# Two MLP layers with fp32 products split in high and low parts: side work of POOL, VectorE and ScalarE put in another order

## The chip, the core and the metric

The kernel runs on one core of one Trainium2 chip. Its time is the device time of one execution in microseconds (us). The kernel before took 128.1 us, the median of 3 runs (127.71 to 128.27). TensorE does the matrix products, VectorE, ScalarE and POOL (GpSimd) the elementwise work, SyncE issues the loads and stores.

## The reference, cut to what matters

For each of 8 batch rows (256 positions, 128 features) two layers are added to x. Layer 0 picks one expert of 8 by the largest condition value; layer 1 mixes the two best experts and adds a shared one:

```python
up = x @ wu.T + bu; gate = x @ wg.T + bg        # H = 256, of expert argmax(cond)
x = x + (silu(up) * gate) @ wd.T + bd
def mlp(x, g, u, d):                             # I = 512
    return (gelu_tanh(x @ g) * (x @ u)) @ d
x = x + w0 * mlp(x, expert0) + w1 * mlp(x, expert1) + mlp(x, shared)   # w: top-2 softmax weights
```

## The kernel before, in words

**Products.** An fp32 number a is split as a_hi (rounded to the short form that TensorE takes at full rate, type fp32r) and a_lo = a - a_hi. A product is then three matmuls: hi by hi, lo by hi, hi by lo (`product3`, lines 740 to 746). In rows 0 and 1, layer 0 is done with unsplit fp32 matmuls (lines 760 to 788), so its splits start with row 2 (`AHEAD = 2`).

**Who splits.** ScalarE rounds (CAST): the weights of layer 0 (w0, line 443), of the experts of layer 1 (w1, lines 452 and 531), of the shared expert (line 536), x (line 431), x1, which is x after layer 0 (line 492), and the hidden values h (line 488). The remainders are subtractions: of weights and x on POOL (w0 line 339, shared line 345, w1 lines 351 and 357, x line 362, x1 line 383), of h on VectorE (line 679). In the first row VectorE also takes the second piece of shared (`rest_shared(1)`, line 583), x1 of row 0 (line 652) and x of row 2 (`rest_x`, line 672).

**Order.** Each row of layer 1 is 6 steps: two for shared (k = 0), two for expert 1 (k = 1), two for expert 2 (k = 2). In step s TensorE computes gate and up of step s + 2 (`up1`), then the down product of step s (`down1`); in step 1 it also does `up0`, in step 5 `down0`, both of layer 0 for row b + 2. Every engine runs its own list, written out by hand in `layer1` of its block, and waits on semaphores; nothing is reordered at run time. ScalarE does gelu of step s + 1 and rounds h of step s; VectorE multiplies gelu by up (`product`, lines 663 and 667) for step s + 1 and takes h_lo of step s. Between these stands the side work: residual sums (line 643), and the silu of layer 0 as tanh (ScalarE, line 468), sigmoid (POOL line 378, VectorE line 608 for row 2), silu (VectorE, line 616). The tables `W0_AT` and `W1_AT` (lines 62 and 64) say in which step ScalarE rounds, and POOL subtracts, each piece of w0 and w1.

**Waits.** `up0` of row 2 waits for w0's remainder, `x_first_lo` from `rest_x` and the residual (lines 792 to 797). `up1` waits for the split of its weights (lines 822 to 827) and for gelu and h_lo of earlier steps, which free its PSUM buffers. On SyncE's queue the load of expert 2 for row b + 2 waits for POOL's down remainder of row b (line 288), and the load of w0 for row b + 4 stands behind it.

Of the kernel before, what the change touches and what calls it, by code (L numbers as in the profile page):

```python
# [13 lines left out]
F32 = mybir.dt.float32  # L14
# [56 lines left out]
def program(nc, x_t, cond, w0_packed, w1_packed, shared_packed, out_t):  # L71
    ctx = ExitStack()
    with ctx:
# [257 lines left out]
        @block.gpsimd  # L331
        def _(pool):

            def rest_w0(b, n):

                lo, hi = W0_PIECES[n]
                cols = slice(*W0_SPLIT[n])
                pool.wait_ge(w0_hi_done, (b - AHEAD) * 2 + n + 1)
                nc.gpsimd.tensor_tensor(w0_lo[:, cols], raw0(b)[:, lo:hi], w0_hi[:, cols].bitcast(F32),
                                        ALU.subtract).then_inc(w0_lo_done, 1)  # L340

            def rest_shared(n):
                lo, hi = SHARED_PIECES[n]
                pool.wait_ge(shared_hi_done[n], 1)
                nc.gpsimd.tensor_tensor(w1_lo[0][:, lo:hi], w1_raw[0][0][:, lo:hi], w1_hi[0][:, lo:hi].bitcast(F32),
                                        ALU.subtract).then_inc(shared_split[n], 1)

            def rest_w1(k, n, pieces, odd):
                lo, hi = W1_PIECES[n]
                pool.wait_ge(w1_hi_done, pieces)  # L350
                nc.gpsimd.tensor_tensor(w1_lo[k][:, lo:hi], w1_raw[k][odd][:, lo:hi], w1_hi[k][:, lo:hi].bitcast(F32),  # L351
                                        ALU.subtract).then_inc(w1_split[k][n], 1)

            def rest_w1_first(n):
                lo, hi = W1_FIRST[n]
                pool.wait_ge(w1_hi_first[n], 1)
                nc.gpsimd.tensor_tensor(w1_lo[1][:, lo:hi], w1_raw[1][0][:, lo:hi], w1_hi[1][:, lo:hi].bitcast(F32),
                                        ALU.subtract).then_inc(w1_first_split, 1)

            def rest_x(b):  # L360
                pool.wait_ge(x_hi_done, b - AHEAD + 1)
                nc.gpsimd.tensor_tensor(row(x_lo, b), row(x, b), row(x_hi, b).bitcast(F32),
                                        ALU.subtract).then_inc(x_lo_done, 1)

            def halve_bias(b):

                pool.wait_ge(w0_loaded[b % W0_RING], b // W0_RING * 16 + 16)
                if b > AHEAD:
                    pool.wait_ge(x1_done, b)
                nc.gpsimd.tensor_scalar(half_bup0[:, :], raw0(b)[:, BIAS0:BIAS0 + C0], 0.5, None,  # L370
                                        ALU.mult).then_inc(bias0_ready, 1)

            def sigmoid(b):

                pool.wait_ge(tanh0_done, b)
                if b > AHEAD:
                    pool.wait_ge(silu0_done, b - 1)
                nc.gpsimd.tensor_scalar(sigmoid0[:, :], tanh0[:, :], 0.5, 0.5, ALU.mult, ALU.add
                                        ).then_inc(sigmoid0_done, 1)

            def rest_x1(b):
                pool.wait_ge(x1_hi_done, b + 1)
                nc.gpsimd.tensor_tensor(row(x1_lo, b), row(x1, b), row(x1_hi, b).bitcast(F32),
                                        ALU.subtract).then_inc(x1_lo_done, 1)

            def layer1(b, odd, first=False, with0=True, last=False, residual=True):

                pieces = b * len(W1_AT) + len(W1_AT) - 1
                for s in range(STEPS):
                    if first and s == 1:  # L390
                        rest_w1(*W1_AT[0][:2], pieces, 0)
                    elif s in W1_AT and not (first and s == 0):
                        k, n, ahead = W1_AT[s]
                        if not ahead or not last:
                            rest_w1(k, n, pieces + sorted(W1_AT).index(s), (odd + ahead) % 2)
                    if s in W0_AT and with0 and not (first and s == 0):
                        rest_w0(b + AHEAD, W0_AT[s])
                    if s == BIAS_AT and with0 and not first:
                        halve_bias(b + AHEAD)
                    if s == X_LO_AT and residual:  # L400
                        rest_x1(b + 1)
                    if s == SIGMOID_AT and with0 and not first:
                        sigmoid(b + AHEAD)
                    if s == X_AT and b + AHEAD + 1 < B:
                        rest_x(b + AHEAD + 1)

            rest_shared(0)
            halve_bias(1)
            pool.wait_ge(shared_split[1], 1)
            sigmoid(1)  # L410
            rest_w1_first(0)
            rest_shared(2)
            rest_w1_first(1)
            halve_bias(AHEAD)
            rest_w0(AHEAD, 0)
            rest_w1(2, 0, 1, 0)
            rest_w1(1, 1, 2, 0)
            layer1(0, 0, first=True)
            for b in range(1, B):
                layer1(b, b % 2, with0=b + AHEAD < B, last=b == B - 1, residual=b < B - 1)  # L420
# [3 lines left out]
        def _(act):  # L424
# [38 lines left out]
            def half_tanh(b):  # L463

                act.wait_ge(bias0_ready, b)
                act.wait_ge(up0_ready, b)
                for c in range(C0):
                    ins = nc.scalar.activation(chunk(tanh0, c), up0_at(b, c), ACT.Tanh,
                                               bias=half_bup0[:, c:c + 1], scale=0.5)
                ins.then_inc(tanh0_done, 1)  # L470
# [62 lines left out]
            def round_shared(n):  # L533
                lo, hi = SHARED_PIECES[n]
                act.wait_ge(shared_loaded[n], 16)
                nc.scalar.copy(w1_hi[0][:, lo:hi], w1_raw[0][0][:, lo:hi]).then_inc(shared_hi_done[n], 1)
# [7 lines left out]
            silu(0)  # L544
            nc.scalar.activation(table_out[:, 1:2], table_in[:, :], ACT.Gelu_apprx_tanh)
            round_shared(1)
            half_tanh(1)
            round_w1_first(0)
            round_shared(2)
            gelu(0, 0)  # L550
            round_w1_first(1)
# [6 lines left out]
        def _(dve):  # L558
# [15 lines left out]
            for b in range(B - 1):  # L574
# [1 line left out]
            step(nc.vector.max(top_v[:, B - 1, :], cond_sb[:, B - 1, :]))  # L576
            nc.vector.tensor_tensor(top_d[:, :, :], top_v[:, :, :], top_v[:, :, 0:1].to_broadcast([P, B, E]),
                                    ALU.subtract).then_inc(top_d_done, 1)

            def rest_shared(n):  # L580
                lo, hi = SHARED_PIECES[n]
                dve.wait_ge(shared_hi_done[n], 1)
                nc.vector.tensor_tensor(w1_lo[0][:, lo:hi], w1_raw[0][0][:, lo:hi], w1_hi[0][:, lo:hi].bitcast(F32),
                                        ALU.subtract).then_inc(shared_split[n], 1)

            def softmax_sum():
                dve.wait_ge(top_e_done, 1)
# [98 lines left out]
            def layer1(b, odd, first=False, residual=True, with0=True, last=False):  # L686

                for s in range(STEPS):
                    if last and s == STEPS - 2:
                        rest_h(b * STEPS + s, s)  # L690
                        product(b * STEPS + s + 1, b, s + 1, HALF)
                    elif last and s == STEPS - 1:
                        rest_h(b * STEPS + s, s, HALF)
                    elif first and s in (0, SILU_AT):
                        rest_h(b * STEPS + s, s)
                        product(b * STEPS + s + 1, b, s + 1)
                    else:
                        if s < STEPS - 1:
                            product(b * STEPS + s + 1, b, s + 1)
                        else:  # L700
                            product((b + 1) * STEPS, b + 1, 0)
                        rest_h(b * STEPS + s, s)
                    if first and s == 0:
                        rest_x(AHEAD)
                    if s == 0 and not first:
                        residual1(b - 1)
                    if residual:
                        if s == (X_HI_AT if first else RESIDUAL_AT):
                            residual0(b + 1)
                    if first and s == TANH_AT:  # L710
                        sigmoid(AHEAD)
                        silu(AHEAD)
                    if with0:
                        if s == SILU_AT and not first:
                            silu(b + AHEAD)
                        if s == PRODUCT_AT:
                            product0(b + AHEAD)
                        if s == REST_AT:
                            rest_h0(b + AHEAD)
# [5 lines left out]
            residual0(0)  # L725
            round_x1(0)
            rest_x1(0)
            rest_shared(1)
            silu(1)
            product(0, 0, 0)  # L730
            product0(1)
# [214 lines left out]
```

## Time and profile before

| what | value |
|---|---|
| profiled execution, span of its instructions | 128.25 us, 126.4 us |
| busy TensorE, weight loads | 121.7 us (96%), 116.7 us (92%) |
| busy VectorE, ScalarE, POOL | 90.2, 100.5, 87.1 us |
| mean granted TensorE clock | 0.999 |
| line 351, POOL, 1024 and 512 columns | 2.41 and 1.31 us each |
| line 370, POOL, half_bup | median 0.215 us, longest 0.395 |
| line 663, VectorE, product with the mixing weight | 0.754 us |
| line 616, VectorE, silu of one row | 0.88 us for two |
| issue of w1's first piece | at 6.15 us |
| loads of w1 (768 KB), of w0 (386.5 KB) to landing | 4.8, 5.6 us |

The span runs from the first to the last instruction. A weight load (PEld) precedes each matmul and overlaps the one before; when TensorE has to wait for a semaphore, the weight load behind the wait starts late. A row of VectorE, ScalarE or POOL gives the start and the length of one operation; the next one of the same engine may start shortly before the end of the one in front.

### The profile page before, as it was taken

What the parts mean: (1) busy time and instruction counts of PE and PEld (TensorE: products, weight loads), DVE (VectorE), ACT (ScalarE), POOL (GpSimd) and SP (SyncE); (2) the same over time, 40 slices, a digit from 0 to 9 for tenths busy, and PEclk for the clock granted to TensorE, in tenths of its full rate; (3) what the DMA queues carried; (4) which work ended last, traced back from release to release, by engine and by line L of the source; (5) the groups of instructions that cost most, each with busy time, mean ns of one, the idle gap of its engine ahead of it and who ended that gap; (6) DMA issues with size and microseconds to landing.
All of it is one profiled execution on the core that took longest, in us unless ns stands there. A gap on an engine that the chain in (4) does not pass through costs nothing.

```text
span 126.4 us, 2834 instructions
## 1 busy us (share of the span) xinstructions
PE 121.7 (96%) x1008; PEld 116.7 (92%) x1008; DVE 90.2 (71%) x176; ACT 100.5 (80%) x187; POOL 87.1 (69%) x76
## 2 busy tenths in 40 slices
PE   7969999999999999999999999999999999999991
PEld 2259999999999999999999999999999999999991
DVE  1375895997729974798739974698639975758591
ACT  4388999998679977998779977998769966985660
POOL 0121999999977995699587995699566971597000
PEclk9999999999999999999999999999999999999999
DMA  3789998495495029700783029300780010001001
GB/s 89 209 253 342 424 418 352 134 309 198 132 339 196 0 71 341 258 0 0 265 278 127 0 48 350 150 0 5 243 296 0 5 44 3 0 0 42 5 0 42
DMA packets 5934, 18.85 MB, mean 149 GB/s; under 512 B 800, under 2 KB 1952, under 8 KB 5920
## 3 DMA queue, kind: packets, MB, share of 16 engines
q1 hardware_dynamic: 5776, 18.41, 41.5%
q10 hardware_dynamic: 144, 0.26, 0.8%
q8 instruction: 8, 0.13, 0.5%
q14 instruction: 6, 0.05, 0.1%
HBM read 17.62 MB, written 1.05 MB: 148 GB/s over the span
## 4 chain that ended last, share of the span: by engine, by line
PE 91%; DMA 4%; DVE 1%; ACT 1%; SPq 1%; issue 1%; ACTq 0%
PE up_ps L742 11%; PE up_ps L746 11%; PE up_ps L743 11%; PE gate_ps L746 10%; PE gate_ps L742 10%; PE gate_ps L743 10%; PE out_ps L746 9%; PE out_ps L742 9%; PE out_ps L743 9%; DMA w_raw<-w 3%; PE up_ps L765 1%; DMA route_sb<-cond 1%; PE out_ps L786 1%; PE up_ps L786 1%; PE gate_ps L774 1%; ACT silu L460 1%
## 5 line engine op out<-in xcount | busy, mean ns | idle before, releaser
L351 POOL TENSOR_TENSOR w_lo<-w_raw,w_hi 128x512 fp32r<-128x512 f32 (+1 forms) x31 | 56.5, 1844 | 10.4 <-ACT w_hi L452 10.2
L663 DVE SCALAR_TENSOR_TENSOR up_ps<-gelu_h,mix,up_ps 128x512 f32<-128x512 f32 x31 | 23.4, 754 | 23.4 <-PE up_ps L746 22.4
L481 ACT ACTIVATE gelu_h<-gate_ps 128x512 f32<-128x512 f32 (+1 forms) x49 | 28.9, 592 | 10.3 <-PE gate_ps L746 10.1
L742 PE MATMUL up_ps<-x_hi,w_hi 128*128 128x256 f32 x107 | 29.6, 277 | 0.0
L743 PE MATMUL gate_ps<-x_hi,w_lo 128*128 128x256 f32 x107 | 29.5, 276 | 0.0
L746 PE MATMUL gate_ps<-x_lo,w_hi 128*128 128x256 f32 x107 | 29.5, 276 | 0.0
L742 PE MATMUL gate_ps<-x_hi,w_hi 128*128 128x256 f32 x107 | 29.5, 276 | 0.0
L743 PE MATMUL up_ps<-x_hi,w_lo 128*128 128x256 f32 x107 | 29.5, 276 | 0.0
L746 PE MATMUL up_ps<-x_lo,w_hi 128*128 128x256 f32 x107 | 29.5, 276 | 0.0
L679 DVE TENSOR_TENSOR h_lo<-up_ps,h_hi 128x512 fp32r<-128x512 f32 x42 | 28.7, 684 | 0.1
L452 ACT CAST w_hi<-w_raw 128x512 fp32r<-128x512 f32 (+1 forms) x31 | 26.0, 841 | 2.1 <-PE out_ps L746 2.1
L488 ACT CAST h_hi<-up_ps 128x512 fp32r<-128x512 f32 x42 | 24.5, 583 | 0.5 <-DVE up_ps L663 0.4
L746 PE MATMUL out_ps<-h_lo,w_hi 128*128 128x256 f32 x86 | 23.9, 278 | 0.0
L743 PE MATMUL out_ps<-h_hi,w_lo 128*128 128x256 f32 x86 | 23.7, 276 | 0.0
L742 PE MATMUL out_ps<-h_hi,w_hi 128*128 128x256 f32 x86 | 23.7, 276 | 0.0
L742 PEld LDWEIGHTS up_ps<-x_hi,w_hi 128*128 128x128 f32 x107 | 20.1, 188 | 0.1
L743 PEld LDWEIGHTS up_ps<-x_hi,w_lo 128*128 128x128 f32 x107 | 20.1, 188 | 0.0
L746 PEld LDWEIGHTS up_ps<-x_lo,w_hi 128*128 128x128 f32 x107 | 20.1, 188 | 0.0
L746 PEld LDWEIGHTS gate_ps<-x_lo,w_hi 128*128 128x128 f32 x107 | 20.1, 188 | 0.0
L742 PEld LDWEIGHTS gate_ps<-x_hi,w_hi 128*128 128x128 f32 x107 | 20.1, 188 | 0.0
L743 PEld LDWEIGHTS gate_ps<-x_hi,w_lo 128*128 128x128 f32 x107 | 20.1, 188 | 0.0
L746 PEld LDWEIGHTS out_ps<-h_lo,w_hi 128*128 128x128 f32 x86 | 16.1, 188 | 0.1
(100 smaller groups left out, 196.0 us busy)
## 6 DMA issues: line engine op xcount, KB each, us to landing
w_raw<-w SPq DMA_DIRECT2D x15, 768.0 KB, 4.8
w_raw<-w SPq DMA_DIRECT2D x7, 386.5 KB, 5.6
out_t<-x SPq DMA_DIRECT2D x8, 128.0 KB, 4.3
w_raw<-shared SPq DMA_DIRECT2D x3, 256.0 KB, 5.0
w_raw<-w SPq DMA_DIRECT2D x1, 512.0 KB, 6.4
x<-x_t SPq DMA_DIRECT2D x1, 512.0 KB, 7.9
w_raw<-w SPq DMA_DIRECT2D x1, 258.5 KB, 3.3
x<-x_t ACTq DMA_DIRECT2D x1, 256.0 KB, 2.8
```

What stands on the lines that cost most here:

```text
L351: nc.gpsimd.tensor_tensor(w1_lo[k][:, lo:hi], w1_raw[k][odd][:, lo:hi], w1_hi[k][:, lo:hi].bitcast(F32), ALU.subtract).then_inc(w1_split[k ...
L452: nc.scalar.copy(w1_hi[k][:, lo:hi], w1_raw[k][odd][:, lo:hi]).then_inc(w1_hi_done, 1)
L460: nc.scalar.activation(chunk(silu0[b], c), up0_at(b, c), ACT.Silu, bias=bias0(b, c)).then_inc(silu0_first, 1)
L481: nc.scalar.activation(gelu_h[s % H_RING][:, cols], gate1_ps[s % GATE_RING][:, cols], ACT.Gelu_apprx_tanh).then_inc(gelu_done, 1)
L488: nc.scalar.copy(h_hi[slot(n)][:, cols], h_at(s, parts)[:, cols]).then_inc(h_hi_done, 1)
L663: ins = nc.vector.scalar_tensor_tensor(h_at(s, parts)[:, cols], gelu_h[r][:, cols], mix[:, bass.ds(b * TOP_K + k - 1, 1)], up, ALU.mult, A ...
L679: nc.vector.tensor_tensor(h_lo[r][:, cols], h_at(s, parts)[:, cols], h_hi[r][:, cols].bitcast(F32), ALU.subtract).then_inc(h_lo_done, 1)
L742: nc.tensor.matmul(out, w_hi, m_hi, start=start, stop=False)
L743: nc.tensor.matmul(out, w_lo, m_hi, start=False, stop=False)
L746: return nc.tensor.matmul(out, w_hi, m_lo, start=False, stop=stop)
L765: last = nc.tensor.matmul(up0_at(b, c), raw0(b)[:, cols], row(x, b), start=True, stop=True)
L786: last = nc.tensor.matmul(out0_at(b), raw0(b)[:, cols], chunk(h0_at(b), c), start=c == 0, stop=c == C0 - 1)
```

## The change

Four edits. POOL does the piece of w0 before the piece of w1 where both stand in one step. That is step 0 of rows 1 to 5. The second remainder of shared goes from VectorE to POOL, where a bare wait stood. ScalarE rounds w1's first piece before the tanh of row 1. VectorE, in row 0, does the x remainder of row 2 in step 1 behind the residual (it was in step 0), and the silu of row 2 in step 3 (it was in step 2).

```diff
@@ POOL, layer1
                     if first and s == 1:
                         rest_w1(*W1_AT[0][:2], pieces, 0)
-                    elif s in W1_AT and not (first and s == 0):
+                    if s in W0_AT and with0 and not (first and s == 0):
+                        rest_w0(b + AHEAD, W0_AT[s])
+                    if s in W1_AT and not (first and s < 2):
...
-                    if s in W0_AT and with0 and not (first and s == 0):
-                        rest_w0(b + AHEAD, W0_AT[s])
@@ POOL, before the rows
             halve_bias(1)
-            pool.wait_ge(shared_split[1], 1)
+            rest_shared(1)
             sigmoid(1)
@@ ScalarE, before the rows
             round_shared(1)
+            round_w1_first(0)
             half_tanh(1)
-            round_w1_first(0)
@@ VectorE, layer1
-                    if first and s == 0:
-                        rest_x(AHEAD)
...
+                    if first and s == X_HI_AT:
+                        rest_x(AHEAD)
                     if first and s == TANH_AT:
                         sigmoid(AHEAD)
-                        silu(AHEAD)
                     if with0:
-                        if s == SILU_AT and not first:
+                        if s == SILU_AT:
                             silu(b + AHEAD)
@@ VectorE, before the rows (and its own rest_shared is gone)
-            rest_shared(1)
             silu(1)
```

The order of POOL's instructions, the difference in row 1 from the last x remainder of row 0 on; L351 are pieces of w1, L339 of w0:

```order
 L362 TENSOR_TENSOR x_lo<-x,x_hi 128x256
 L351 TENSOR_TENSOR w_lo<-w_raw_1,w_hi 128x1024 x2
-L351 TENSOR_TENSOR w_lo<-w_raw_1,w_hi 128x512 x2
+L351 TENSOR_TENSOR w_lo<-w_raw_1,w_hi 128x512
 L339 TENSOR_TENSOR w_lo<-w_raw,w_hi 128x512
+L351 TENSOR_TENSOR w_lo<-w_raw_1,w_hi 128x512
 L370 TENSOR_SCALAR half_bup<-w_raw 128x2
 L339 TENSOR_TENSOR w_lo<-w_raw,w_hi 128x256
```

The 512-column piece of w0 has passed one 512-column piece of w1; it repeats in rows 2 to 5.

ScalarE's instructions at the start, the difference; L536 rounds shared, L531 the first pieces of w1, L468 is the tanh:

```order
 L545 ACTIVATE table_out<-table_in 128x1
 L536 CAST w_hi<-w_raw_0 128x512
+L531 CAST w_hi<-w_raw_0 128x512
 L468 ACTIVATE tanh<-up_ps,half_bup 128x256 x2
-L531 CAST w_hi<-w_raw_0 128x512
 L536 CAST w_hi<-w_raw_0 128x512
 L481 ACTIVATE gelu_h_0<-gate_ps 128x512
```

The tanh now stands behind a rounding that waits for a load of its own.

VectorE's instructions in row 0, steps 0 to 3, before; L667 and L663 are products, L679 h_lo, L643 the residual:

```order
L667 TENSOR_TENSOR up_ps<-gelu_h_1,up_ps 128x512
L672 TENSOR_TENSOR x_lo<-x,x_hi 128x256
L663 SCALAR_TENSOR_TENSOR up_ps<-gelu_h_2,mix,up_ps 128x512
L679 TENSOR_TENSOR h_lo<-up_ps,h_hi 128x512
L643 SCALAR_TENSOR_TENSOR x<-up_ps,w_raw,x 128x256
L663 SCALAR_TENSOR_TENSOR up_ps<-gelu_h_0,mix,up_ps 128x512
L679 TENSOR_TENSOR h_lo<-up_ps,h_hi 128x512
L608 TENSOR_SCALAR sigmoid<-tanh 128x512
L616 SCALAR_TENSOR_TENSOR silu_0<-up_ps,w_raw,sigmoid 128x256 x2
L679 TENSOR_TENSOR h_lo_apart<-up_ps,h_hi_apart 128x512
L663 SCALAR_TENSOR_TENSOR up_ps<-gelu_h_1,mix,up_ps 128x512
L663 SCALAR_TENSOR_TENSOR up_ps<-gelu_h_2,mix,up_ps 128x512
```

The same stretch now; L661 and L657 are the products, L673 h_lo, L637 the residual, L666 the x remainder, L610 the silu:

```order
L661 TENSOR_TENSOR up_ps<-gelu_h_1,up_ps 128x512
L657 SCALAR_TENSOR_TENSOR up_ps<-gelu_h_2,mix,up_ps 128x512
L673 TENSOR_TENSOR h_lo<-up_ps,h_hi 128x512
L637 SCALAR_TENSOR_TENSOR x<-up_ps,w_raw,x 128x256
L666 TENSOR_TENSOR x_lo<-x,x_hi 128x256
L657 SCALAR_TENSOR_TENSOR up_ps<-gelu_h_0,mix,up_ps 128x512
L673 TENSOR_TENSOR h_lo<-up_ps,h_hi 128x512
L602 TENSOR_SCALAR sigmoid<-tanh 128x512
L673 TENSOR_TENSOR h_lo_apart<-up_ps,h_hi_apart 128x512
L657 SCALAR_TENSOR_TENSOR up_ps<-gelu_h_1,mix,up_ps 128x512
L610 SCALAR_TENSOR_TENSOR silu_0<-up_ps,w_raw,sigmoid 128x256 x2
L657 SCALAR_TENSOR_TENSOR up_ps<-gelu_h_2,mix,up_ps 128x512
```

The x remainder has passed one product, one h_lo and one residual; the silu has passed one h_lo and one product.

## Rows read from the trace of the kernel before

**Rows 1.** The page: the chain that ended last, by engine.
```profile
PE 91%; DMA 4%; DVE 1%; ACT 1%; SPq 1%; issue 1%; ACTq 0%
```

**Rows 2.** Timeline, weight loads around 34 us. Columns: start us, length us, engine, line, operation.
```profile
33.73 0.19 PEld L746 LDWEIGHTS out_ps<-h_lo,w_hi 128*128 128x128 f32 x1
...
34.05 0.19 PEld L742 LDWEIGHTS up_ps<-x_hi,w_hi 128*128 128x128 f32 x1
```

**Rows 3.** Timeline, POOL, the remainder of w0 of row 3.
```profile
32.70 1.29 POOL L339 TENSOR_TENSOR w_lo<-w_raw,w_hi 128x512 fp32r<-128x512 f32 x1
```

**Rows 4.** Timeline, POOL in row 0.
```profile
12.35 0.63 POOL L378 TENSOR_SCALAR sigmoid<-tanh 128x512 f32<-128x512 f32 x1 [2.45 <-DVE w_lo L583]
...
12.93 1.31 POOL L357 TENSOR_TENSOR w_lo<-w_raw,w_hi 128x512 fp32r<-128x512 f32 x1
...
18.30 2.42 POOL L351 TENSOR_TENSOR w_lo<-w_raw,w_hi 128x1024 fp32r<-128x1024 f32 x1
```

**Rows 5.** Timeline, weight loads in row 0 that open a wait.
```profile
12.27 0.19 PEld L756 LDWEIGHTS gate_ps<-x_lo,w_hi 128*128 128x128 f32 x1
...
14.54 0.19 PEld L742 LDWEIGHTS gate_ps<-x_hi,w_hi 128*128 128x128 f32 x1
...
19.52 0.19 PEld L742 LDWEIGHTS up_ps<-x_hi,w_hi 128*128 128x128 f32 x1
...
20.88 0.19 PEld L742 LDWEIGHTS gate_ps<-x_hi,w_hi 128*128 128x128 f32 x1
...
26.36 0.19 PEld L742 LDWEIGHTS out_ps<-h_hi,w_hi 128*128 128x128 f32 x1
```

**Rows 6.** Timeline, VectorE in row 0.
```profile
13.01 0.88 DVE L616 SCALAR_TENSOR_TENSOR silu<-up_ps,w_raw,sigmoid 128x256 f32<-128x256 f32 x2 [0.74 <-POOL sigmoid L378]
...
15.89 0.69 DVE L667 TENSOR_TENSOR up_ps<-gelu_h,up_ps 128x512 f32<-128x512 f32 x1
...
17.60 0.68 DVE L679 TENSOR_TENSOR h_lo<-up_ps,h_hi 128x512 fp32r<-128x512 f32 x1
...
18.20 0.47 DVE L643 SCALAR_TENSOR_TENSOR x<-up_ps,w_raw,x 128x256 f32<-128x256 f32 x1
...
25.28 0.69 DVE L679 TENSOR_TENSOR h_lo<-up_ps,h_hi 128x512 fp32r<-128x512 f32 x1
```

**Rows 7.** Timeline, VectorE, operations on two SBUF tiles.
```profile
6.43 0.69 DVE L593 TENSOR_TENSOR rw<-top_e,row_b 128x16 f32<-128x16 f32 x1
...
7.60 0.17 DVE L600 TENSOR_TENSOR rw_n<-rw,row_b 128x16 f32<-128x16 f32 x1
...
11.23 0.43 DVE L652 TENSOR_TENSOR x_lo<-x,x_hi 128x256 fp32r<-128x256 f32 x1
...
16.48 0.54 DVE L672 TENSOR_TENSOR x_lo<-x,x_hi 128x256 fp32r<-128x256 f32 x1
```

**Rows 8.** Timeline, POOL beside them.
```profile
5.83 1.26 POOL L345 TENSOR_TENSOR w_lo<-w_raw,w_hi 128x512 fp32r<-128x512 f32 x1 [5.40 <-ACT w_hi L536]
...
15.45 1.30 POOL L357 TENSOR_TENSOR w_lo<-w_raw,w_hi 128x512 fp32r<-128x512 f32 x1
...
16.70 0.40 POOL L370 TENSOR_SCALAR half_bup<-w_raw 128x2 f32<-128x2 f32 x1
```

**Rows 9.** Timeline, ScalarE in row 0.
```profile
10.54 0.62 ACT L536 CAST w_hi<-w_raw 128x512 fp32r<-128x512 f32 x1 [0.45 <-DMA w_raw<-shared]
...
11.31 0.84 ACT L468 ACTIVATE tanh<-up_ps,half_bup 128x256 f32<-128x256 f32 x2
...
16.61 0.59 ACT L488 CAST h_hi<-up_ps 128x512 fp32r<-128x512 f32 x1
...
17.09 1.05 ACT L452 CAST w_hi<-w_raw 128x1024 fp32r<-128x1024 f32 x1
...
22.37 0.58 ACT L488 CAST h_hi_apart<-up_ps 128x512 fp32r<-128x512 f32 x1
```

**Rows 10.** DMA issues between 6.1 and 6.2 us: KB each, us from issue to landing.
```profile
w_raw<-w SPq DMA_DIRECT2D x1, 256.0 KB, 5.1
```

More of the change, by code:

```diff
@@ L578, in _ @@
                                     ALU.subtract).then_inc(top_d_done, 1)
[L580 to L584, printed above, removed]
             def softmax_sum():
```

## The prediction

> **What bounds the kernel now.** I read the chain that ended last first: 91% of it is matmuls [rows 1]. The weight loads show how dense they are: from 12 us on one starts every 0.11 us, and I found one real hole, behind out_ps at 33.73: the next is due at 33.84 and starts at 34.05 [rows 2]. It opens up0 of row 3 and waits for the remainder of w0's first part, which POOL ends at 32.70 + 1.29 = 33.99 [rows 3]; 0.06 us later TensorE goes on. So at most 0.2 us can be won, and all else is a question of slack. I therefore compared, for row 0, when each operand is ready with when TensorE's weight load asks for it.
>
> Small slacks of before, each counting the 0.06 us of a semaphore: the remainder of w1's first piece is ready at 12.93 + 1.31 = 14.24, asked for at 14.54; the 1024-column remainder of expert 2 is ready at 18.30 + 2.42 = 20.72, asked for at 20.88: slack 0.10 [rows 4, 5]. h_lo of step 4 is ready at 25.28 + 0.69 = 25.97, asked for at 26.36: slack 0.33 [rows 5, 6].
>
> **A lock that the change leans on.** VectorE's first product of two SBUF tiles, rw, takes 0.69 us, and its twin rw_n 0.17 [rows 7]. It starts at 6.43 inside POOL's remainder of 5.83 to 7.09 [rows 8] and ends at 7.12: it did its 0.17 us only from 6.95, when POOL was nearly through. So VectorE was blocked whole, until 0.14 us before POOL's end. The x_lo remainders say the same: L652 takes 0.43 with POOL waiting, L672 takes 0.54 with its first 0.11 us under POOL's L357, which ends at 16.75, and POOL's next op, half_bup, takes 0.40 where its median is 0.215 (the table of the profile) [rows 7, 8]. Only VectorE's ops on two SBUF tiles, and its copies and scalings in SBUF, show it; those that read PSUM do not.
>
> The Trainium skill, "SBUF — State Buffer", section "Who interferes with whom", states this as an exclusive lock: who issues first keeps the shared ports for the whole instruction. By that rule a 256-column remainder that meets a 1024-column one can cost over 2 us, where a rule of shared bandwidth would cost a few tenths. The trace agrees with the lock (0.69 against 0.17 us).
>
> **The change, part by part.**
>
> 1. POOL takes w0 ahead of w1 in step 0 of rows 1 to 5. w0's part of row 3 would end one 1.25 us op earlier, at about 32.75 plus the delay from below, and is asked for at 33.84: the hole goes, -0.20 us. w1's down part of expert 2 comes 1.3 us later, and POOL may wait some 0.4 us more for ScalarE, which rounds w0 second. Its user is step 4 of the same row, some 9 us on. Behind that wait stand two loads on SyncE's queue for each row (expert 2 of row b+2, w0 of row b+4). They shift by 1.3 to 1.7 us; they land in 4.8 and 5.6 us (table) and are used more than a row, some 14 us, later. Cost 0, price if that cover were gone: 1.3 us a row.
>
> 2. shared's second remainder on POOL, w1's first rounding ahead of the tanh. ScalarE ends shared's rounding at 10.54 + 0.62 = 11.16 [rows 9]; w1's piece, issued at 6.15, lands 5.1 later, at 11.25 [rows 10]. Its rounding takes 0.62 and the two tanh 0.84 [rows 9], so the tanh end by 12.71 instead of 12.15, and a POOL wait adds 0.09: 12.80. POOL's remainder starts at 11.16 + 0.08 = 11.24, one hundredth behind VectorE's x1_lo, which starts at 11.23 and takes 0.43 [rows 7]. If VectorE holds the ports, POOL loses about 0.3 us and ends near 12.85: shared's piece is asked for about 13.2, so it holds. POOL's sigmoid thus starts at 12.80 instead of 12.35 [rows 4], and w1's first remainder ends at 12.80 + 0.58 + 1.30 = 14.68, ready 14.74 against 14.54: +0.20. Bounds: 12.50 for POOL's end with no collision and tanh at once (+0.05 at the matmuls), and a landing later by the 0.56 us that the runs of before spread over (+0.7). VectorE loses a 0.69 us remainder, but it had waited for this sigmoid anyway: its gain is 0.
>
> 3. VectorE, row 0. silu(1) goes from 13.01 to 13.45. The ops behind it follow each other about 0.09 us before the end of the one in front (17.60 + 0.68 gives 18.20 [rows 6]), and lose one short wait: product 1 goes from 15.89 to 16.23, ends at 16.92, and ScalarE's rounding of h 1 starts at t = 16.96 where it was at 16.61 [rows 6, 9]. On ScalarE the 1024 rounding follows 0.48 later and takes 1.05 [rows 9], and POOL can start its 1024 remainder at t + 1.61 = 18.57. On VectorE h_lo 1 starts at t + 0.62, residual0 0.60 later and the moved x_lo of row 2 0.40 after that: t + 1.62 = 18.58. **These two meet within 0.02 us**, and they hang on the same t, so a shift upstream doesn't part them. x_lo used to run at 16.48, between two POOL ops. I take VectorE first: the recorded start of an op that follows another lies before the other's end, so its reads may well come first. Then x_lo is ready at 19.07, asked for at 19.52 [rows 5]: cost 0. POOL loses about 0.35 us, as in part 2, and ends at 18.57 + 2.42 + 0.35 = 21.34, ready 21.40 against 20.88: TensorE is then +0.52 in all. The low end is +0.2 (no blocking), the high end the first rival.
>
> 4. silu(2) behind product 4. Rounding 3 on ScalarE waits for TensorE (+0.52), so h_lo 3 can start at 22.37 + 0.58 + 0.52 + 0.04 = 23.51 [rows 9]. Each next op starts 0.09 before the end of the one in front: product 4 +0.60, silu +0.67, product 5 +0.79, h_lo 4 +0.67: 26.24, end 26.93, ready 26.99 against 26.36 + 0.52 = 26.88: +0.1. What was 0.33 of slack has paid for most of the 0.79 us of silu. Bounds 0 and +0.5. Behind it down0, asked for some 0.6 us after its operand before, holds.
>
> Later rows keep their order on VectorE and ScalarE. A hole is never made good, since TensorE has no other idle time after it. Sum: -0.20 + 0.20 + 0.32 + 0.10 = +0.4 us. The profiled execution took 128.25 us with a span of 126.4; it would be about 126.8 and 128.65. It lies 0.15 above the median of 128.1, so on the median's scale: **128.5 us**, with its own range 128.1 to 128.9.
>
> **The rivals.** Under 0.5% (0.64 us) a measurement of this kernel can't be told from no change.
>
> *POOL first at 18.57* (slower). For it: the tie above, and that VectorE has one more path (product 2 behind gelu 2) by which it may be 0.05 us late. Against it: the reads of a running pipeline. It decides as soon as x_lo of row 2 starts behind POOL's 1024-column op. x_lo is then held to 18.57 + 2.42 - 0.14 = 20.85, ends at 21.28, and up0 of row 2 starts at 21.34 instead of 19.52: +1.8. The later slacks of POOL are covered by that, silu's +0.1 stays, the -0.20 too: +1.7, 129.8 us. By the Trainium skill's rule, whoever issues first keeps the ports, which is this case; the rows don't say who issues first.
>
> *POOL first at 11.24.* If shared's piece lands a few hundredths sooner, x1_lo of row 0 is held to 12.37, ends at 12.80, and TensorE, which asks at 12.27 [rows 5], waits 0.6. Much of part 2 hides in it; parts 3 and 4 leave about 0.25: 0.6 + 0.25 - 0.2 = +0.65, 128.75 us.
>
> *Only the hole goes.* If the landings are earlier than in this execution, so that POOL is less late, and both ties go well, nothing is left but -0.20: 127.9 us. Against it: w1's landing at 11.25 and the tanh behind it. A gain of 0.5% has no place in this trace, as the matmuls have no more holes.
>
> **How the numbers follow.** Forecast 0.40, POOL first at 18.57 0.37, POOL first at 11.24 0.10, only the hole 0.13. Slower by over 0.5%: all 0.37, half of 0.10 and 0.11 of the forecast's (its upper tail past 128.74): 0.53. Faster: 0.05, from the last case with the spread of the runs. Same: 0.42. The range has to reach both clusters: 127.8 to 130.0 us.
>
> **What would show it.** Right: the wait before up0 of row 3 is gone; POOL's sigmoid of row 1 starts near 12.8; a weight load due at 14.54 is 0.2 late and the one due at 20.88 about 0.5; x_lo of row 2 takes 0.43. First rival: x_lo of row 2 takes over 2 us, and up0 of row 2 starts near 21.3. Second: x1_lo of row 0 takes over 1 us. Wrong altogether: holes in later rows, where I expect none, or a start before 12 us that has changed.

## The result, and the profile after

The changed kernel took 130.38 us, the median of 4 runs (129.68 to 130.87), against 127.99 us before (4 runs, 127.71 to 128.27): a ratio of 1.018, with a 95% interval of 1.013 to 1.024. It is slower, by 2.4 us, and lies outside the predicted range (127.8 to 130.0). The first rival, POOL first at 18.57, is what happened; its 129.8 us was still 0.6 short.

The page of the changed kernel, engines and the chain that ended last; both answer to [rows 1]:

```profile
span 128.5 us, 2834 instructions
...
PE 121.7 (95%) x1008; PEld 117.4 (91%) x1008; DVE 91.6 (71%) x175; ACT 100.7 (78%) x187; POOL 88.4 (69%) x77
...
PE 91%; DMA 3%; issue 2%; DVE 1%; ACT 1%; SPq 1%; ACTq 0%
```

TensorE's busy time is the same 121.7 us; the span is 2.1 longer and "issue" has grown from 1% to 2%: TensorE waited more. Its weight loads (start us, length us) show where:

```profile
14.19 0.19 PEld L738 LDWEIGHTS up_ps<-x_lo,w_hi 128*128 128x128 f32 x1
14.47 0.19 PEld L734 LDWEIGHTS gate_ps<-x_hi,w_hi 128*128 128x128 f32 x1
...
19.40 0.19 PEld L738 LDWEIGHTS out_ps<-h_lo,w_hi 128*128 128x128 f32 x1
21.04 0.19 PEld L734 LDWEIGHTS up_ps<-x_hi,w_hi 128*128 128x128 f32 x1 [1.45 <-issue]
...
27.77 0.19 PEld L738 LDWEIGHTS up_ps<-x_lo,w_hi 128*128 128x128 f32 x1
28.08 0.19 PEld L734 LDWEIGHTS out_ps<-h_hi,w_hi 128*128 128x128 f32 x1
```

With 0.11 us as the usual step these are holes of 0.17, 1.53 and 0.20 us. The hole of [rows 2] before up0 of row 3 is gone. The long one is up0 of row 2, asked for at 19.52 in [rows 5]. VectorE's timeline names its cause:

```profile
16.72 0.75 DVE L657 SCALAR_TENSOR_TENSOR up_ps<-gelu_h,mix,up_ps 128x512 f32<-128x512 f32 x1
17.38 0.68 DVE L673 TENSOR_TENSOR h_lo<-up_ps,h_hi 128x512 fp32r<-128x512 f32 x1
17.98 0.48 DVE L637 SCALAR_TENSOR_TENSOR x<-up_ps,w_raw,x 128x256 f32<-128x256 f32 x1
18.38 2.60 DVE L666 TENSOR_TENSOR x_lo<-x,x_hi 128x256 fp32r<-128x256 f32 x1
```

The x remainder, which took 0.54 us in [rows 7], takes 2.60. POOL and ScalarE beside it:

```profile
18.30 2.39 POOL L351 TENSOR_TENSOR w_lo<-w_raw,w_hi 128x1024 fp32r<-128x1024 f32 x1
```

```profile
16.02 0.60 ACT L481 ACTIVATE gelu_h<-gate_ps 128x512 f32<-128x512 f32 x1
16.68 0.59 ACT L488 CAST h_hi<-up_ps 128x512 fp32r<-128x512 f32 x1
17.17 1.57 ACT L452 CAST w_hi<-w_raw 128x1024 fp32r<-128x1024 f32 x2
```

POOL started its 1024-column piece at 18.30, VectorE came 0.08 us later and could do its own work only when POOL was done: 18.38 + 2.60 = 20.98, and 0.06 us later TensorE goes on.

One more loss has no hole. Counted over the same 6 us, the weight loads of before and after (us, busy, count, TensorE's granted clock, DMA share, GB/s), before:

```profile
36.00:42.00 6.00, 6.00 (x55) 1.00 0.55 200
```

and after:

```profile
36.00:42.00 6.00, 6.00 (x53) 1.00 0.64 221
```

At a granted clock of 1.00 in both, TensorE takes fewer weight loads in the same time: from start to start 0.118 us each instead of 0.113. This lasts from 28.1 to 46.3 us. Laid side by side, load by load, the changed kernel stands like this against before (with an earlier start, from a load that landed sooner): -0.24 at 12 us, -0.02 at 17, +1.52 at 23, +1.78 at 30, and +2.15 from 46 to the end, where the -0.20 of row 3's hole is already in. The stretch alone is worth 0.63 us: 2.15 + 0.20 less the 1.52 before the wait at 28.08 and the 0.20 of that wait.

### The profile page after: what moved, and what is told of

Read it like the earlier page. It is cut to its first block, busy times and chain, and to the rows that moved or that the text cites. A ratio compares the mean times of both kernels' runs of the same rounds, so it can differ in the third digit from the quotient of the medians.

```text
span 128.5 us, 2834 instructions
## 1 busy us (share of the span) xinstructions
PE 121.7 (95%) x1008; PEld 117.4 (91%) x1008; DVE 91.6 (71%) x175; ACT 100.7 (78%) x187; POOL 88.4 (69%) x77
## 4 chain that ended last, share of the span: by engine, by line
PE 91%; DMA 3%; issue 2%; DVE 1%; ACT 1%; SPq 1%; ACTq 0%
PE up_ps L734 11%; PE up_ps L735 11%; PE up_ps L738 11%; PE gate_ps L734 10%; PE gate_ps L735 10%; PE gate_ps L738 10%; PE out_ps L738 9%; PE out_ps L734 9%; PE out_ps L735 9%; DMA w_raw<-w 2%; PE up_ps L757 1%; DMA route_sb<-cond 1%; PE out_ps L778 1%; PE gate_ps L766 1%; PE up_ps L778 1%
## 5 line engine op out<-in xcount | busy, mean ns | idle before, releaser
L351 POOL TENSOR_TENSOR w_lo<-w_raw,w_hi 128x512 fp32r<-128x512 f32 (+1 forms) x31 | 56.4, 1843 | 10.3 <-ACT w_hi L452 10.2
L657 DVE SCALAR_TENSOR_TENSOR up_ps<-gelu_h,mix,up_ps 128x512 f32<-128x512 f32 x31 | 23.3, 753 | 22.4 <-PE up_ps L738 22.3
L481 ACT ACTIVATE gelu_h<-gate_ps 128x512 f32<-128x512 f32 (+1 forms) x49 | 28.8, 590 | 10.9 <-PE gate_ps L738 10.4
L673 DVE TENSOR_TENSOR h_lo<-up_ps,h_hi 128x512 fp32r<-128x512 f32 x42 | 28.7, 684 | 0.1
L339 POOL TENSOR_TENSOR w_lo<-w_raw,w_hi 128x512 fp32r<-128x512 f32 (+1 forms) x12 | 12.3, 1028 | 8.1 <-ACT w_hi L443 8.1
```

Of the source, the lines that this page charges most:

```text
L481: nc.scalar.activation(gelu_h[s % H_RING][:, cols], gate1_ps[s % GATE_RING][:, cols], ACT.Gelu_apprx_tanh).then_inc(gelu_done, 1)
L657: ins = nc.vector.scalar_tensor_tensor(h_at(s, parts)[:, cols], gelu_h[r][:, cols], mix[:, bass.ds(b * TOP_K + k - 1, 1)], up, ALU.mult, A ...
L673: nc.vector.tensor_tensor(h_lo[r][:, cols], h_at(s, parts)[:, cols], h_hi[r][:, cols].bitcast(F32), ALU.subtract).then_inc(h_lo_done, 1)
```

## The experiments

Three theories. **Lock**: POOL's 1024-column instruction keeps VectorE's two-tile operation out for its whole length. **Place**: the x remainder is simply too late in its new step. **Stretch**: the wait before the down product of step 4 sets off the slow weight loads ("the stretch" from here on), and the silu in its new place makes that wait. Ratios are against before, in runs on the same chip.

**1. The x remainder back in step 0** (e1).

```diff
+                    if first and s == 0:
+                        rest_x(AHEAD)
-                    if first and s == X_HI_AT:
-                        rest_x(AHEAD)
```

> The changed kernel with one edit undone: the x remainder of row 2 stands in step 0 again. Theory (POOL's 1024-column remainder locks VectorE out of SBUF's shared ports): x_lo takes 0.43 to 0.55 us instead of 2.60, the 1.53 us hole before up0 of row 2 is gone. What then stays of the change: product 2 and h_lo 1 are 0.4 us later, silu still sits before product 5, so the wait for h_lo 4 stays (0.2 us or more), and with it perhaps the slower run of weight loads (0.118 instead of 0.113 us each). Time 128.3 to 128.9 us. Rival (the x remainder is late because of its place alone, any operation there would be): the same time, but then the experiment with the 1024 columns cut in two must not help.

Measured: 128.88 us, ratio 1.0054 (1.0023 to 1.0084). The x remainder takes 0.42 us and the long hole is gone. The wait before the down product of step 4 (0.20 us at 26.55) stays, and so does the stretch, from there to 45.0. This profile fell into the second rival of the prediction, at the start. VectorE and POOL, 10.4 to 11.2 us:

```profile
10.65 1.28 POOL L345 TENSOR_TENSOR w_lo<-w_raw,w_hi 128x512 fp32r<-128x512 f32 x1 [1.08 <-ACT w_hi L536]
10.81 1.40 DVE L646 TENSOR_TENSOR x_lo<-x,x_hi 128x256 fp32r<-128x256 f32 x1
```

Here POOL's remainder of shared was first, x_lo of row 0 took 1.40 us instead of 0.43, and TensorE waited 0.42 at 12.26. In the profile of the changed kernel it was VectorE at 11.00 and POOL at 11.13. The order of these two changes from execution to execution.

**2. The x remainder in step 1, alone in the kernel before** (e2).

```diff
-                    if first and s == 0:
-                        rest_x(AHEAD)
...
+                    if first and s == X_HI_AT:
+                        rest_x(AHEAD)
```

> The kernel before with one edit alone: the x remainder of row 2 in step 1. Lock theory: VectorE reaches it at about 18.2 us (17.14 + 0.67 for the product, +0.60, +0.40) or up to 18.6 if h is rounded late; POOL's 1024-column remainder starts at 18.3. If VectorE comes first, x_lo takes 0.43 and the time is 127.9 to 128.3; if second, x_lo takes over 2 us, up0 of row 2 starts at 21.0 instead of 19.5 and the time is 129.4 to 130. Product 1 now is followed by product 2 without the remainder between, which frees 0.46 us, so the tie is as close as in the changed kernel. Rival (no lock, shared bandwidth): x_lo under 0.9 us in either case, no hole.

Measured: median 129.14 us over 10 runs, ratio 1.0051 (1.0012 to 1.0090), and they stand in two groups: five from 128.11 to 128.36, five from 129.13 to 129.52. The profile is one of the upper group (129.15). VectorE and POOL in it:

```profile
17.82 2.56 DVE L672 TENSOR_TENSOR x_lo<-x,x_hi 128x256 fp32r<-128x256 f32 x1
```

```profile
17.71 2.38 POOL L351 TENSOR_TENSOR w_lo<-w_raw,w_hi 128x1024 fp32r<-128x1024 f32 x1
```

0.11 us behind POOL costs 2.1 us on VectorE and a hole of 1.42 on TensorE. The two groups, 1 us apart, are what a tie would leave; that the lower group is the one where VectorE came first is inferred, no profile fell in it.

**3. POOL's 1024 columns as two instructions of 512** (e8).

```diff
-            rest_w1(2, 0, 1, 0)
+            pool.wait_ge(w1_hi_done, 1)
+            for at in (0, DOWN1 // 2):
+                cols = slice(at, at + DOWN1 // 2)
+                ins = nc.gpsimd.tensor_tensor(w1_lo[2][:, cols], ...)
+            ins.then_inc(w1_split[2][0], 1)
```

> The changed kernel, with POOL's first 1024-column remainder of expert 2 (row 0) done as two instructions of 512 columns. Lock theory, held for one whole instruction: VectorE's x_lo, which comes 0.08 us behind the start of the first, gets the ports at its end, 1.15 us after its start, and ends some 0.4 us later: it takes 1.4 to 1.6 us instead of 2.60 and is ready at about 19.9; the hole before up0 of row 2 shrinks from 1.53 to 0.4 to 0.5 us. POOL loses 0.2 to 0.4 us. Time 129.0 to 129.5. Rival (VectorE is slowed by something else, or the lock is released only when POOL has nothing queued): x_lo still takes 2.5 us or more and the time stays at 130.3.

Measured: 128.97 us, ratio 1.0053 (1.0006 to 1.0099). VectorE:

```profile
18.80 1.48 DVE L671 TENSOR_TENSOR x_lo<-x,x_hi 128x256 fp32r<-128x256 f32 x1
```

POOL's first half:

```profile
18.69 1.30 POOL L419 TENSOR_TENSOR w_lo<-w_raw,w_hi 128x512 fp32r<-128x512 f32 x1 [0.30 <-ACT w_hi L457]
```

VectorE came 0.11 us behind it. x_lo now takes 1.48 us instead of 2.60, the hole before up0 of row 2 shrinks from 1.53 to 0.34, and nothing on VectorE was moved. So the length of one POOL instruction sets the wait: Lock holds, and Place as the only cause falls. The profiled execution was the slowest of the five runs (129.72 us): POOL was first at the start as well (a wait of 0.52 at 12.73), and the stretch is there.

**4. The x remainder one operation earlier, ahead of the residual** (e10).

```diff
                         if s == (X_HI_AT if first else RESIDUAL_AT):
+                            if first:
+                                rest_x(AHEAD)
                             residual0(b + 1)
-                    if first and s == X_HI_AT:
-                        rest_x(AHEAD)
```

> The changed kernel with the x remainder of row 2 still in step 1, but one operation earlier, ahead of the residual. It is asked for some 0.4 us sooner, so it finds POOL in the last part of w0's remainder, not in the 1024-column one. Lock theory: it waits 0 to 0.3 us, takes 0.45 to 0.75 us, POOL's 1024-column piece is late by 0.2 to 0.4 us; the hole before up0 of row 2 is gone, and the time falls by about 1.3 us to 128.8 to 129.2 (silu's wait and the slow stretch stay). Rival (the place in step 1 as such is too late): x_lo stays at 2 us or more.

Measured: 128.69 us, ratio 1.0058 (1.0038 to 1.0078). VectorE, then POOL:

```profile
18.15 0.42 DVE L666 TENSOR_TENSOR x_lo<-x,x_hi 128x256 fp32r<-128x256 f32 x1
```

```profile
18.44 2.41 POOL L351 TENSOR_TENSOR w_lo<-w_raw,w_hi 128x1024 fp32r<-128x1024 f32 x1 [0.37 <-ACT w_hi L452]
```

Still in step 1, but 0.29 us ahead of POOL's piece: 0.42 us, no hole before up0 of row 2. The step is not too late; 0.4 us of order decides 1.5 us of time. The wait at step 4 stays (0.20 us at 26.85), but no stretch follows it.

**5. The silu back in step 2** (e3).

```diff
                         sigmoid(AHEAD)
+                        silu(AHEAD)
                     if with0:
-                        if s == SILU_AT:
+                        if s == SILU_AT and not first:
```

> The changed kernel with the silu of row 2 in step 2 again. The long x_lo stays (2.6 us) and so does the 1.5 us hole before up0 of row 2. The wait for h_lo 4 (0.20 us at 28.1) goes. Theory A on the slow stretch of weight loads from 28.1 to 46.8 us (0.118 us each, 0.57 us in all): it is set off by that wait, so it goes too, and the time falls by 0.7 to 0.8 us against the changed kernel, to about 129.6. Theory B (it comes from the long hole, or from POOL's new order): it stays, and the time falls by 0.2 us only.

Measured: 129.81 us, ratio 1.0161 (1.0109 to 1.0213). The wait at 28.08 is gone and so is the slow stretch; the long x_lo (2.58) stays, with a hole of 1.57. This fits Theory A, but one profile can't show it: experiments 4, 6, 7 and 8 have profiles with the wait and without the stretch.

**6. The silu in step 3, alone in the kernel before** (e6), and once more (e6b).

```diff
                         sigmoid(AHEAD)
-                        silu(AHEAD)
...
-                        if s == SILU_AT and not first:
+                        if s == SILU_AT:
```

> The kernel before with one edit alone: the silu of row 2 in step 3, behind product 4. h_lo 4 shifts by some 0.5 to 0.8 us against a slack of 0.33: a wait of 0.15 to 0.3 us before the down product of step 4, near 26.4. If that wait alone sets off the slow stretch of weight loads, it appears here too (0.118 us each, to about 44 us, +0.5 us), and the time is 128.6 to 128.9. If the slow stretch needs the other edits, the time is 128.2.

> The kernel before with the silu of row 2 in step 3, looked at again: its first profiled execution took 127.84 us and had 0.20 us of wait and no slow stretch, while its other runs took 128.57 and more. If a profile now falls in the upper group (128.5 and more), its weight loads run at 0.118 us from the wait on to about 44 us; if they run at 0.113, the upper group has another cause.

Measured: 128.63 us, ratio 1.0069 (1.0032 to 1.0107), 7 runs from 127.84 to 129.91. Weight loads of the profiled execution, which was the fastest of them:

```profile
25.83 0.19 PEld L745 LDWEIGHTS up_ps<-x_lo,w_hi 128*128 128x128 f32 x1
26.14 0.19 PEld L741 LDWEIGHTS out_ps<-h_hi,w_hi 128*128 128x128 f32 x1
```

The edit alone makes the wait of 0.20 us, but behind it the slow loads last only to 26.8. A second profiled execution (128.08 us) shows the same wait and no stretch. The other runs lie 0.7 us higher, where a stretch would put them, but none of these was profiled: inferred, not shown.

**7. A wait without a new order: the silu of row 2 computed twice** (e9).

```diff
+                        if first and s == 4:
+                            for c in range(C0):
+                                nc.vector.scalar_tensor_tensor(chunk(silu0[1], c), up0_at(AHEAD, c), ...)
                         rest_h(b * STEPS + s, s)
```

> The kernel before with the silu of row 2 computed a second time, ahead of h_lo 4, into a tile that nobody reads any more (0.79 us of extra work on VectorE, no order changed). Theory (a wait before the down product of step 4 can set off the slow stretch of weight loads): a wait of 0.4 to 0.5 us near 26.4, and some or all runs 0.5 us slower still: 128.4 without the stretch, 129.0 with it, the runs in two groups. Rival (the stretch comes from the new order of products and silu, not from a wait): all runs near 128.4, and 0.113 us a weight load from 26.5 on.

Measured: 128.64 us, ratio 1.0036 (1.0013 to 1.0059), 10 runs from 128.19 to 129.12. The wait came, 0.51 us at 27.12, and in the profile no stretch. So a wait there can't be enough by itself, in size or place. The runs don't fall into clear groups, and their spread doesn't settle the rival.

**8. Where the stretch ends: the h tile set apart** (e12, e13), and two more profiled executions of the changed kernel (a2, a3). In the profile before, a short run of slow loads goes with each down product that reads the h tile of `APART` (steps 3, 11, 23, 35 of the 48; from 24.3, 42.9, 71.5 and 100.1 us), and ends 1.3 us after that product starts.

```diff
-APART = (0, 3, 11, 23, 35)
+APART = (0, 3, 6, 11, 23, 35)   # e12
+APART = (0, 3, 23, 35)          # e13
```

> The changed kernel with one number more in APART: the h tile of step 6 (row 1, step 0) lies apart too. Theory (a stretch of slow weight loads, once set off, lasts until the next down product that reads the tile set apart): where the stretch begins near 28.1 us it ends near 35 instead of 46.8, so 0.35 us less: medians 129.9 to 130.0 against 130.3. Rival (it ends for another reason): it still ends near 46.8.

> The changed kernel with step 11 taken out of APART. Theory: the stretch, once begun near 28.1 us, isn't ended near 45 and goes on for tens of us, until step 23 near 73 us at the latest: 0.8 us or more slower, 131 us. Rival (step 11 has nothing to do with its end): it still ends near 46.8, 130.3.

> The changed kernel itself, looked at again. The 2.6 us x_lo and the hole before up0 of row 2 come again in about the size seen, if VectorE again arrives just behind POOL; the wait before the down product of step 4 comes again (0.20 us); the slow stretch comes again if it belongs to that wait and this placement, and is absent if it is a matter of chance.

> The changed kernel itself, a third look, with the same expectation: the hole of 1.3 to 1.6 us before up0 of row 2 and the 0.20 us wait in each, the slow stretch in all or in some.

Measured: the two further executions of the changed kernel, 130.34 and 130.22 us, both have the long x_lo (2.60 and 2.56), the hole (1.53 and 1.43) and the stretch, which ends at 46.3. With the first profile that is three of three.

With step 6 set apart: 129.72 us, ratio 1.012 (1.005 to 1.020), the four runs within 129.64 to 129.89. A new short run of slow loads goes with the down product of step 6 (32.8 to 34.0 us). The forecast of this run can't be judged: behind the wait of 0.20 at 27.91 the loads are at 0.113 us again from 28.7 on, 4 us before step 6, so there was no stretch that the tile could have ended.

With step 11 not set apart: ratio 1.021 (1.011 to 1.031), two runs at 129.65 and 129.75 and two at 131.44 and 131.54. Its profile, one of the lower, has no stretch, and the short run of step 11 is gone while those of steps 23 and 35 stay. So the short runs belong to the tile set apart: one came and one went with it. The upper two runs fit a stretch that begins and now finds no end until step 23 (45 us of loads that are 0.0045 us longer in each 0.113 make 1.7 us; measured 1.8), but no profile of them was taken.

Where slow loads go on, they end at such a product: the five stretches (three of the changed kernel, e1, e8) 1.3 us after the down product of step 11 starts. Shorter ones, behind the wait at about 21 us in e2, e13, e7 and a3 (20.4 to 26.7 us in e2), end behind the down product of step 3. That step 11 ends the stretch is supported by this, not shown by an edit.

What begins it is a wait of any kind, and not always. In the 18 profiles TensorE waits 23 times between 19 and 36 us, for 0.07 to 1.57 us, before down products as well as before up0 and gate. Behind each of the 23 at least two loads are slow (0.117 to 0.122 us), also at the hole of [rows 2] in the kernel before. In 14 cases the rate is 0.113 again within 7 loads; in 9 the slow loads go on to the next down product that reads the tile set apart. The 11 waits before the down product of step 4 split 5 to 6, with the same 0.20 us on both sides (e1, e8 with, e6, e10 without). What decides is open. DMA traffic doesn't: it took a share of 0.63 and 0.64 between 36 and 42 us in e12 and e13, without the stretch, and 0.64 in the changed kernel and 0.56 in e1, with it.

**9. POOL's w0 ahead of w1, alone** (e5), and again (e5b): the diff is the first block of the change.

> The kernel before with one edit alone: POOL takes w0 ahead of w1 in step 0 of rows 1 to 5. The wait before up0 of row 3 (0.20 us at 34.05) goes, nothing else moves: 0.2 us faster, 127.8 to 127.95 against 128.0. If the later rows were to feel w1's piece 1.3 to 1.7 us later, a new wait would stand before the down product of step 4; I expect none.

> The kernel before with POOL's w0 ahead of w1 alone, timed again to narrow the interval: the first time gave 127.74 against 127.97 us with an interval that holds 1. Expected 0.15 to 0.2 us faster (the wait at 34.05 is gone), a ratio of 0.9985 again.

Measured: 127.74 against 127.97 us, ratio 0.9985 (0.9957 to 1.0013), and 127.86 against 128.00, ratio 0.9997 (0.9967 to 1.0026). In both profiles the hole before up0 of row 3 is gone and no new one stands in later rows. Load by load against before both gain 0.21 us at the loads of up0 of row 3. (The second profiled execution, of 129.41 us, started 1.4 us late, before 12 us, for another reason.) This is the best version found, but its gain is below what these runs can tell from nothing.

**10. Shared's remainder on POOL, w1's rounding ahead of the tanh, alone** (e7): the second and third edits of the change.

> The kernel before with one pair of edits alone: shared's second remainder on POOL, and w1's first rounding ahead of the tanh. Where VectorE comes first at about 11 us, x_lo of row 0 takes 0.43, POOL's remainder 1.4 to 1.6, POOL's sigmoid is 0.2 to 0.4 late, and the matmuls wait 0.2 us near 14.5 and a little near 20.9: 128.2 to 128.4. Where POOL comes first, x_lo of row 0 takes 1.4, and the matmuls wait 0.4 to 0.5 near 12.3, less later: 128.4 to 128.7. The x remainder of row 2 stays short (0.43 to 0.55).

Measured: 128.47 us, ratio 1.0037 (1.0012 to 1.0062). VectorE was first at the start (x_lo 0.43), the matmuls wait 0.14 at 14.70 and 0.12 at 21.16: 0.26 us that POOL's later start costs. Behind the second wait the loads stay slow to 26.0. The hole before up0 of row 3 stays too.

**11. Both moves on VectorE mended** (e11): e10's order for x, e3's for the silu.

> The changed kernel with both moves on VectorE mended: the x remainder of row 2 in step 1 ahead of the residual, the silu of row 2 in step 2. What stays is POOL's new order and shared's remainder on POOL. No wait for h_lo 4 and so no slow stretch of weight loads; no hole before up0 of row 2 or row 3. What stays is the price of shared's remainder on POOL (0.2 to 0.5 us): 128.0 to 128.4, all runs close together. If the spread of up to 1 us stays, the slow stretch has another cause than the wait before a down product.

Measured: 128.24 us, ratio 1.0023 (0.9994 to 1.0052). The profile has holes of 0.16 and 0.12 us, x_lo of row 2 takes 0.66, no stretch. All but 0.2 us of the change's loss of 2.4 is gone by moving two operations on one engine, and the interval of what is left includes no change. Nine of ten runs lie within 128.05 to 128.66.

## Why the prediction was wrong, step by step

**Part 1 (POOL takes w0 first)** held: the hole of [rows 2] went, and the later rows show nothing. Measured by itself: 0.21 us of weight loads.

**Part 2 (shared on POOL)** held in mechanism, and its sum was near. Forecast +0.20 at the matmul due at 14.54; measured +0.17. I had POOL's sigmoid at 12.80. It came at 12.54, where TensorE's start lay 0.24 earlier: w1's rounding began at 11.07 and not behind a landing at 11.25, and the tanh ended at 12.43. POOL's loss behind VectorE was 0.16, where I had 0.3, so the near sum owes something to luck. The hundredth between VectorE and POOL at 11.2 is a real tie: five profiles (the changed kernel's third, e1, e8, e10, e12) show POOL first and TensorE waiting 0.40 to 0.55 there.

**Part 3 (the x remainder)** is the step that failed, where I wrote "I take VectorE first". The start of POOL's piece I had right: ScalarE's rounding at t = 16.68, POOL at t + 1.62. VectorE's arrival I had at t + 1.62, from h_lo 1 at t + 0.62. It started at t + 0.70 = 17.38, since it stood behind product 2, and product 2 behind gelu 2, which ended at 16.62 and let it go only at 16.72, not 0.04 later. That was the path named in the first rival, "by which it may be 0.05 us late"; it was 0.08. My reason for the other side, that a pipelined read comes before its recorded start, had no row behind it. The runs speak against it: in every meeting of an x remainder with a POOL piece the earlier recorded start won, by 0.03 us for POOL (10.82 against 10.85 in e10) as by 0.05 for VectorE (10.86 against 10.91 in a2). The price of the rival was sized well: +1.8 said, and TensorE went from -0.24 at the start to +1.52 behind the hole, 1.76 in all with the 0.2 of part 2 inside. The Trainium skill's "SBUF — State Buffer", section "Who interferes with whom", says that who issues first keeps the ports and the other blocks; the runs agree, with 2.60 us under a 1024-column instruction, 1.48 under a 512-column one, and 0.42 ahead of it. One reading of the trace of before was off: x_lo at 16.48 lay 0.27 us, not 0.11, under POOL's piece, which ended at 16.75. It was held for only 0.11 us of them, which fits the release 0.14 us before POOL's recorded end.

**Part 4 (the silu)** was mis-sized: 0.1 said, a wait of 0.20 measured, alone (e6) as well as with the rest.

```profile
27.28 0.68 DVE L673 TENSOR_TENSOR h_lo<-up_ps,h_hi 128x512 fp32r<-128x512 f32 x1
```

The load behind it starts at 28.08, 0.12 us after this ends, and it is 0.11 to 0.12 in all eleven profiles with this wait. I had counted 0.06, the value of POOL's and the x remainder's hand-over, so the slack of before was 0.27 us and not 0.33. The rest is h_lo 4 itself: against TensorE it came 0.48 us later than before, where I had 0.44. The mechanism, that slack eaten by the silu, held.

**What no step had**: the slow stretch, 0.63 to 0.65 us in the five profiles that have it. With it the first rival's 129.8 becomes the measured 130.4. It begins at the wait before step 4 in all five, and none of the seven profiles without that wait has it; but six with the wait, e12 and e13 among them, have no stretch. So the wait is needed as far as these profiles go, and not enough. What else it takes stays open.

The range failed on its upper side by the same tie and by the missing stretch. A tie with 1.5 us on one side and nothing known of who wins should have been carried to the rival's own upper end, not cut at 130.0.

## What to carry to other kernels

Before an operation on two SBUF tiles is moved on VectorE, look at which POOL instruction will be running there: the price of arriving just behind it is the whole length of that instruction, so long POOL instructions belong cut or kept away from short urgent ones. When two engines meet within 0.1 us in a forecast, treat both orders as outcomes and price both; the cheap remedy is to change the order by one operation so that the tie is gone. And where TensorE has no slack, count every operation that is put ahead of an operand against the slack of that operand alone.

## What the runs showed of the hardware

- VectorE's 256-column remainder took 0.43 us beside an idle POOL, 1.38 to 1.53 behind a 512-column POOL instruction, 2.56 to 2.60 behind a 1024-column one. Taking 0.43 from its end, it did its work from 0.14 us before POOL's recorded end on (20.55 against 20.69 in the changed kernel). POOL's 1024-column instruction took 2.37 to 2.40 us there, no more than elsewhere (2.42 in the kernel before), but its next one took 1.46 to 1.49 for 1.30. POOL behind VectorE lost 0.11 to 0.24 where it started up to 0.19 us later (1.44 for 1.28 us at 11.13), and nothing at 0.29 us (e11).
- Who was first went by the recorded start, down to differences of 0.03 us (POOL first, e10) and 0.05 us (VectorE first, a2).
- TensorE's weight load started 0.05 to 0.06 us after the end of the remainder that it waited for on POOL or of x_lo on VectorE, and 0.11 to 0.12 after the end of h_lo.
- At a granted clock of 1.00, TensorE's weight loads in these chains of matmuls come every 0.113 or every 0.118 us. Short slow runs go with each down product that reads the h tile set apart, and follow each of the 23 waits between 19 and 36 us. A long one, 18.2 to 18.4 us, followed a wait of 0.07 to 0.20 us before the down product of step 4 in three profiles of the changed kernel, in e1 and in e8, and not in e6 (two profiles), e9, e10, e12 and e13. Why is open.
